# Attention outputs stored undivided with channels on partitions, the division moved to the output projections

**Trace summary.** The page is one execution under the profiler, slowest core; times in us unless marked ns, Lnnn a source line. Parts: engine busy times, 40 slices in busy tenths (PEclk is TensorE's granted clock), DMA queues, the critical chain, the costliest instruction groups (busy, mean ns, idle before and its releaser), DMA issues. The chain is left out here.

```text
span 2491.7 us, 38044 instructions
## 1 busy us (share of the span) xinstructions
PE 2013.8 (81%) x12152; PEld 1344.4 (54%) x12153; DVE 1491.4 (60%) x4189; ACT 1063.8 (43%) x2354; POOL 391.5 (16%) x469
## 2 busy tenths in 40 slices
PE   5888569999999969539999999978106999999633
PEld 3444245555555446325555555547105998999522
DVE  3888567887887345137777877626433444454244
ACT  0112116666666723105666666642123333333233
POOL 0000011111111134111111111100381000000360
PEclk8999859999999989858999999988557999999876
DMA  2555474555555047564555544224483111111442
GB/s 112 171 171 164 157 151 102 108 114 112 111 120 120 10 151 226 175 170 129 156 153 152 140 110 114 60 66 135 156 280 100 49 44 51 51 42 46 150 137 68
DMA packets 228698, 300.97 MB, mean 121 GB/s; under 512 B 89760, under 2 KB 169632, under 8 KB 227024
## 3 DMA queue, kind: packets, MB, share of 16 engines
q1 hardware_dynamic: 218192, 265.51, 38.9%
q0 software_dynamic: 8064, 27.47, 3.2%
q10 hardware_dynamic: 2304, 6.29, 1.1%
HBM read 184.69 MB, written 113.25 MB: 120 GB/s over the span
## 5 line engine op out<-in xcount | busy, mean ns | idle before, releaser
L1807 ACT ACTIVATE a_p<-a_st 128x512 f32<-128x512 f32 (+3 forms) x1536 | 680.5, 495 | 399.0 <-PE a_st L1842 384.6
L1736 DVE CUSTOM_DVE_ANT_0 a_kept<-a_r,mask 128x128 f32<-128x128 f32 (+3 forms) x1024 | 455.2, 485 | 147.0 <-PE a_r L1824 147.0
L1842 PE MATMUL a_st<-a_q,a_k 98*128 98x512 f32 (+3 forms) x1536 | 526.8, 384 | 17.3 <-DMA a_q<-a_mrow 6.1
L1824 PE MATMUL a_r<-a_k,a_q 96*128 96x512 f32 (+3 forms) x1536 | 455.0, 375 | 104.9 <-DMA a_k<-k_high 96.3
L1842 PEld LDWEIGHTS a_st<-a_q,a_k 98*128 98x128 f32 x1536 | 283.3, 190 | 239.5 <-ACT a_p L1807 175.0
L1824 PEld LDWEIGHTS a_r<-a_k,a_q 96*128 96x128 f32 x1536 | 292.7, 200 | 184.5 <-DMA a_k<-k_high 97.1
L1739 DVE TENSOR_REDUCE a_mx<-a_r 128x1 f32<-128x512 f32 x512 | 329.2, 685 | 84.5 <-PE a_r L1824 80.4
L1861 PE MATMUL a_o<-a_p,a_v 128*32 128x512 f32 (+3 forms) x3072 | 338.7, 514 | 0.0
L1718 POOL TENSOR_SCALAR_AFFINE_SELECT a_p<-a_p 128x512 f32<-128x512 f32 x256 | 162.4, 634 | 946.8 <-ACT a_p L1807 946.8
L1271 ACT ACTIVATE ex_gelu<-ex_h,bb 128x256 f32<-128x256 f32 x320 | 125.2, 474 | 126.0 <-PE ex_h L1213 126.0
L1213 PE MATMUL ex_h<-ex_xh,w_high 128*128 128x256 f16 x640 | 175.2, 274 | 0.2 <-issue 0.2
(11 more groups left out here) (182 smaller groups left out, 2354.1 us busy)
## 6 DMA issues: line engine op xcount, KB each, us to landing
a_q<-q_high SPq DMA_DIRECT2D x240, 128.0 KB, 3.5
a_k<-k_high SPq DMA_DIRECT2D x240, 128.0 KB, 3.6
sw<-w_dram SPq DMA_DIRECT2D x16, 1024.0 KB
a_k<-k_low SPq DMA_DIRECT2D x120, 128.0 KB, 3.9
a_q<-q_low SPq DMA_DIRECT2D x120, 128.0 KB, 3.9
sorted_rows<-a_zeros POOLq DMA_DIRECT2D x8, 1280.0 KB, 6.5
ex_xc<-sorted_rows SPq DMA_DIRECT2D x40, 256.0 KB, 2.8
expert_rows<-ex_yc SPq DMA_DIRECT2D x40, 256.0 KB, 2.2
```

Source lines behind the costliest of these rows:

```text
L1736: nc.vector.tensor_tensor_reduce(kept[:, n % BANKS, 0:width], scores, mask[:, 512 - width:512], 1.0, 3 * MASKED, ALU.add, ALU.max, best).t ...
L1807: nc.scalar.activation(prob[:, h, u % KEPT, 0:width], ps_st[s % 3][:, 0:width], ACT.Exp, scale=scale / copies).then_inc(p_ready, 1)
L1824: return nc.tensor.matmul(ps[e][:, 0:width], part_of(0, g, h, 0, depth)[:, qt * P:(qt + 1) * P], part_of(1, g, h, 0, depth)[:, k0 * P:k0 * ...
L1842: nc.tensor.matmul(ps_st[s % 3][:, 0:width], part_of(1, g, h, 0, depth + 2)[:, j * P:(j + 1) * P], part_of(0, g, h, 0, depth + 2)[:, q0:q0 ...
```

**Starting point.**

| what | us |
|---|---|
| median of 3 runs (lowest, highest) | 2498.55 (2490.66, 2498.63) |
| profiled execution, its own time | 2493.53 |
| profiled execution, span | 2491.7 |
| TensorE, VectorE, ScalarE, GpSimd busy | 2013.8, 1491.4, 1063.8, 391.5 |
| TensorE busy from 500 to 780 us, in attention 1 (280 us) | 277.22, granted clock 1.00 |
| TensorE busy from 1300 to 1500 us, in attention 2 (200 us) | 197.83, granted clock 1.00 |
| VectorE: first addition to the projection behind attention 1, last split of keys in that stage | 891.02, 1038.04 |
| VectorE: first addition to the projection behind attention 2, last copy of logits | 1663.18, 1752.08 |

**Computes.**

```python
att = softmax(where(causal, q @ k.T * scale, -inf))   # each head
o = att @ v                                           # attention 1: through l2o and cproj, with biases
x1 = x + layernorm(proj1(o))
n1 = layernorm(x1)
# attention 2 on n1, then
h = layernorm(n1 + o2 @ w_o) * g1 + b1
probs = softmax(h @ wg)                               # routes tokens to experts
```

**Modification.** The attentions no longer turn and divide their outputs. Sixteen columns of ones take the place of one, so that each head's block of 32 partitions holds 16 channels and the sum 16 times; ScalarE's copy of the bank is stored as it is, to a tensor of twice the size with channels as rows. The stage between the attentions loads channels and sums as two tiles with channels on partitions, and VectorE takes the reciprocal of the sums and multiplies, which makes oT; TensorE's transposes and ScalarE's copies of them are gone. In the stage after attention 2 VectorE takes the reciprocal and GpSimd multiplies; that stage is also unrolled, has its statistics in two buffers, normalises on ScalarE instead of VectorE, and has a new order of work.

```diff
 # attention
-            nc.gpsimd.memset(vh[:, :, :, HD, :], 1.0).then_inc(one_column, 1)
-            nc.gpsimd.memset(vh[:, :, :, HD + 1:, :], 0.0).then_inc(one_column, 1)
+            nc.gpsimd.memset(vh[:, :, :, HD:, :], 1.0).then_inc(one_columns, 1)
...
             def store(g, qc):
-                sp.wait_ge(r_free, event_of_output[g, qc] + 1)
+                sp.wait_ge(o_taken, 2 * g + qc + 1)
                 b, hg = divmod(g, H // GROUP)
-                dst = os[2 * b + qc][:, :, hg * GROUP * HD:(hg + 1) * GROUP * HD]
-                sp.dma_start(dst, ob[:, qc].rearrange("p q h d -> p q (h d)")).then_inc(stored[qc], 16)
+                sp.dma_start(os[2 * b + qc, hg * GROUP:(hg + 1) * GROUP], oT[:, qc, :]).then_inc(stored[qc], 16)
...
-            def normalise(g, qc):
...
-                nc.vector.reciprocal(recip[:, qc], o[:, :, :, HD]).then_inc(recip_ready, 1)
...
-                nc.vector.tensor_tensor(ob[:, qc], o[:, :, :, 0:HD], recip[:, qc].unsqueeze(3).to_broadcast([P, 4, 4, HD]), ALU.mult).then_inc(
-                    r_free, 1)
...
             def take_output(g, qc):
                 act.wait_ge(pv_done, UNITS * g + (4 if qc == 0 else UNITS))
                 if g > 0:
-                    act.wait_ge(r_ready, event_of_output[g - 1, qc] + 1)
+                    act.wait_ge(stored[qc], 16 * g)
                 nc.scalar.copy(oT[:, qc, :], ps_o[:, :]).then_inc(o_taken, 1)
...
-            def turn_output(g, qc):
...
-                    last = nc.tensor.transpose(ps_r[n % BANKS][:, q * P:(q + 1) * P], oT[:, qc, q * P:(q + 1) * P], ident)
...
 # between_attentions
-                    sp.dma_start(oc[:, c % 2], os[c]).then_inc(o_in[c % 2], 16)
+                    for cc in range(CC):
+                        heads = os[c, cc * H // CC:(cc + 1) * H // CC]
+                        sp.dma_start(oc[:, c % 2, cc, :], heads[:, 0:HD, :]).then_inc(o_in[c % 2], 16)
+                        sp.dma_start(sums[:, c % 2, cc, :], heads[:, HD:2 * HD, :]).then_inc(sums_in[c % 2], 16)
...
+            def take_oT(c):
+                k = c % 2
+                dve.wait_ge(o_in[k], 16 * CC * (c // 2 + 1))
+                dve.wait_ge(sums_in[k], 16 * CC * (c // 2 + 1))
+                if c > 0:
+                    dve.wait_ge(oT_ready, CC * c)
+                    dve.wait_ge(y_ready, 2 * c)
+                nc.vector.reciprocal(shares[:, :, :], sums[:, k]).then_inc(shares_ready, 1)
+                dve.wait_ge(shares_ready, c + 1)
+                for cc in range(CC):
+                    nc.vector.tensor_tensor(oT[:, cc, :], oc[:, k, cc, :], shares[:, cc, :], ALU.mult).then_inc(oT_ready, 1)
...
+            take_oT(0)
             for c in range(2):
+                take_oT(c + 1)
                 take_y(c)
                 invert(c, Y)
             normalise_x1(0)
...
                     take_y(c + 2)
+                if c + 3 < chunks:
+                    take_oT(c + 3)
                 low(c, 0)
                 if c + 2 < chunks:
                     invert(c + 2, Y)
...
-            def turn_o(c):
...
 # after_attentions
+        @block.gpsimd
...
+                    nc.gpsimd.tensor_tensor(oT[:, cc, :], oc[:, k, cc, :], shares[:, k, cc, :], ALU.mult).then_inc(oT_ready, 1)
...
+            def invert_sums(c):
...
+                nc.vector.reciprocal(shares[:, k], sums[:, k]).then_inc(shares_ready, 1)
...
+            invert_sums(0)
+            invert_sums(1)
+            take_y(0)
+            scale_and_shift(0)
+            for c in range(chunks):
+                if c + 2 < chunks:
+                    invert_sums(c + 2)
+                apply_gain(c)
+                if c > 0:
+                    take_logits(c - 1)
+                if c + 1 < chunks:
+                    take_y(c + 1)
+                    scale_and_shift(c + 1)
+            take_logits(chunks - 1)
...
+            def normalise(c):
...
+                    nc.scalar.activation(yn[:, j], y[:, j], ACT.Identity, bias=shift[:, k, j:j + 1], scale=rstd[:, k, j:j + 1]).then_inc(yn_ready, 1)
...
 # build
-    os = internal("attended", [2 * B, P, NT, C])
+    os = internal("attended", [2 * B, H, 2 * HD, CH])
```

More of the change, by code:

```diff
@@ L523, in between_attentions @@
     ps_p = [t.psum(f"mi_p{n}", [P, CH]) for n in range(4)]
-    oc = t.sbuf("mi_o", [P, 2, NT, C])
+    oc = t.sbuf("mi_o", [P, 2, CC, CH])
+    sums = t.sbuf("mi_sums", [P, 2, CC, CH])
+    shares = t.sbuf("mi_shares", [P, CC, CH])
+    shares_ready = t.sem("mi_shares_ready")
     xc = t.sbuf("mi_x", [P, 2, NT, C])
@@ L537, in between_attentions @@
     vt = t.sbuf("mi_v", [P, 2, NT, C])
-    names = ("turned", "oT_ready", "y_ready", "y_used", "nT_ready", "n_turned", "p_ready", "hi_ready", "lo_ready", "v_ready", "v_used",
+    names = ("oT_ready", "y_ready", "y_used", "nT_ready", "n_turned", "p_ready", "hi_ready", "lo_ready", "v_ready", "v_used",
              "yn_ready", "x1_ready", "n1_ready")
-    turned, oT_ready, y_ready, y_used, nT_ready, n_turned, p_ready, hi_ready, lo_ready, v_ready, v_used, yn_ready, x1_ready, \
+    oT_ready, y_ready, y_used, nT_ready, n_turned, p_ready, hi_ready, lo_ready, v_ready, v_used, yn_ready, x1_ready, \
         n1_ready = (t.sem("mi_" + n) for n in names)
     stats_done, var_ready, std_ready, rstd_ready = ([t.sem(f"mi_{n}{k}") for k in range(2)] for n in ("stats", "var", "std", "rstd"))
-    o_in, x_in, x1_left, n1_left, v_left = ([t.sem(f"mi_{n}{k}") for k in range(2)] for n in ("o_in", "x_in", "x1_left", "n1_left", "v_left"))
+    o_in, sums_in, x_in, x1_left, n1_left, v_left = ([t.sem(f"mi_{n}{k}") for k in range(2)] for n in ("o_in", "sums_in", "x_in", "x1_left", "n1_left", "v_left"))
     out_left = [[t.sem(f"mi_out_left{r}{k}") for k in range(2)] for r in range(4)]
@@ L557, in load_o @@
                     if c >= 2:
-                        sp.wait_ge(turned, CC * (c - 1))
-                    sp.dma_start(oc[:, c % 2], os[c]).then_inc(o_in[c % 2], 16)
+                        sp.wait_ge(oT_ready, CC * (c - 1))
+                    for cc in range(CC):
+                        heads = os[c, cc * H // CC:(cc + 1) * H // CC]
+                        sp.dma_start(oc[:, c % 2, cc, :], heads[:, 0:HD, :]).then_inc(o_in[c % 2], 16)
+                        sp.dma_start(sums[:, c % 2, cc, :], heads[:, HD:2 * HD, :]).then_inc(sums_in[c % 2], 16)
             def load_x(c):
@@ L695, in take_transposed @@
                     nc.scalar.copy(dst[:, cc, :], ps_t[cc][:, :]).then_inc(done, 1)
[L697 to L700, removed]
             def high(c, r):
@@ L707, in high @@
                 nc.scalar.copy(out[:, k, r, 0, :], ps_p[r][:, :]).then_inc(hi_ready, 1)
-            take_oT(0)
-            take_oT(1)
             deviation(0, Y)
-            take_oT(2)
             deviation(1, Y)
@@ L725, in _ @@
                     high(c, r)
-                if c + 3 < chunks:
-                    take_oT(c + 3)
                 if c >= 2:
@@ L740, in turn @@
                     last.then_inc(done, 1)
-            def turn_o(c):
[L743 to L748, removed]
             def turn_n1(c):
                 pe.wait_ge(n1_ready, NT * (c + 1))
-                pe.wait_ge(oT_ready, CC * min(c + 3, chunks))
                 if c > 0:
@@ L788, in values @@
                         last.then_inc(v_ready, 1)
-            turn_o(0)
             project(0)
-            turn_o(1)
             project(1)
-            turn_o(2)
             for c in range(chunks):
@@ L799, in _ @@
                 queries_and_keys(c)
-                if c + 3 < chunks:
-                    turn_o(c + 3)
                 values(c)
@@ L809, in after_attentions @@
     ps_l = t.psum("af_l", [P, NT, E])
-    oc = t.sbuf("af_o", [P, 2, NT, C])
+    oc = t.sbuf("af_o", [P, 2, CC, CH])
+    sums = t.sbuf("af_sums", [P, 2, CC, CH])
+    shares = t.sbuf("af_shares", [P, 2, CC, CH])
     nc1 = t.sbuf("af_n", [P, 2, NT, C])
@@ L817, in after_attentions @@
     hc = t.sbuf("af_h", [P, 2, NT, C])
[L818 to L826, removed]
+    stats = t.sbuf("af_stats", [P, 2, NT, 6])
+    mv = t.sbuf("af_mv", [P, 2, NT, 2])
+    std = t.sbuf("af_std", [P, 2, NT])
+    rstd = t.sbuf("af_rstd", [P, 2, NT])
+    shift = t.sbuf("af_shift", [P, 2, NT])
+    names = ("shares_ready", "oT_ready", "y_ready", "y_used", "stats_done", "var_ready", "std_ready", "rstd_ready", "shift_ready", "yn_ready",
+             "yg_ready", "h_ready", "h_turned", "hT_ready", "l_ready", "l_used")
+    shares_ready, oT_ready, y_ready, y_used, stats_done, var_ready, std_ready, rstd_ready, shift_ready, yn_ready, yg_ready, h_ready, h_turned, \
+        hT_ready, l_ready, l_used = (t.sem("af_" + n) for n in names)
+    o_in, sums_in, n_in, h_left = ([t.sem(f"af_{n}{k}") for k in range(2)] for n in ("o_in", "sums_in", "n_in", "h_left"))
     ident, eps = const(cst, "ident"), const(cst, "eps")
@@ L832, in after_attentions @@
     over_tiles = lambda a: a.unsqueeze(1).to_broadcast([P, NT, C])
+    chunks = 2 * B
     with nc.Block() as block:
```

(193 more changed lines are left out.)

**Effect.** Run time went up by 1.7%.

The changed kernel takes 2537.80 us (median of 4 runs, 2531.44 to 2543.93), against 2496.14 us before: a ratio of 1.017, with a 95% interval of 1.0136 to 1.0203. The change made the kernel some 42 us slower. The profiled execution took 2543.93 us, about 6 us above that median; its span is 2542.2 us against 2491.7 us.

The account below looks back on a forecast made before the run. TensorE was taken to set the pace inside the attentions, the VectorE-GpSimd chain between them. Terms: -38 in the attentions, +30 between them, +19 after attention 2, sum +11, giving 2509 us, range 2480 to 2532.

Parts of the forecast that it names:

- The mechanism: In the two stages behind the attentions: sums repeated in 16 rows make each chunk's reciprocal 128x1024, so division comes back dearer.
- the direction: Whole kernel against the one before: chances 0.24 faster, 0.24 within 0.3%, 0.52 slower.
- the saving in the attentions: Both attentions: 256 output transposes (42.0 us of TensorE) go, saving about 38 us together.
- the filling between the attentions: Before the chunk loop between the attentions: reciprocal and products add some 10 us.
- the stage behind attention 2: After attention 2: plus 3 us for six chunks, less at the end, one reciprocal more in the filling; plus 19 us.
- The price of a reciprocal: VectorE in both stages: some 6.4 ns an element, so 6.7 us for 1024, eight times in each stage.
- The steady loop between the attentions: Chunks of 15.0 us: reciprocal and two products on the VectorE-GpSimd chain add about 8.1 us for each of 5 chunks.
- The end of that stage: End of the stage between the attentions, where stores lag: can give back about 20 us.
- The forecast's way to the other side: Both stages hide the reciprocal if it costs half per element: about 2470 us; faster had chance 0.24.

**Why the forecast of a small loss missed a larger one.**

The main cause of the slowdown is the 16 reciprocals of 128x1024. They took 6.55 us each, and with plain copies in their place, at the same positions and with the same waits, the kernel took 2491.8 us instead of 2537.8, no longer different from the 2490.2 us of the kernel before beside it (ratio 0.9992, interval 0.997 to 1.0015). They are so long because each head's sum stands in 16 rows: the same 64 sums a partition and chunk, if spread without repeats, became 1024 elements a partition, and this engine spent 6.4 ns on each. For 64 elements that would be some 0.6 us, an estimate from the times of 4 and 32 elements; no kernel here ran it.

The mechanism and the direction were forecast, the direction with a chance of little more than a half (0.52); the sum, +11 us, was mis-sized (measured +42 by the medians, +50 between the profiled executions), and the time fell beyond the upper end of the range, 2532 us. Three terms failed: the saving in the attentions (by 14.6 us), the filling between the attentions (13.9 us) and the stage behind attention 2, above all its filling (9.6 us). Together they make up 38 of the 39 us by which the forecast sum fell short of the profiled executions. Filling here means the time from the last copy of an attention until the loop of chunks runs. Term by term:

- **The price of a reciprocal** was right: 6.7 us from two short ones (174 ns for 4 elements, 354 for 32), 6.55 measured.
- **The steady loop between the attentions** was right: the reciprocal and its products were put on the chain between VectorE and GpSimd, with +8.1 us for each of 5 chunks, and the period rose from 15.0 to 22.8 us, +38.4 us for the five. Moving the reciprocal into the time in which VectorE waits for GpSimd did not help (2535.7 us): the wait for x1 vanished and waits for TensorE and ScalarE took its place.
- **The end of that stage**, where late stores lag behind, gave back 22.4 us (20 was said). This end varies: with unchanged code it took 59.7 us in one profiled execution and 52.8 us in another.
- **The saving in the attentions** is the first step that failed: 38 us was said, 23.4 measured. It was read from the busy time of the transposes (42.0 us), 64 blocks of four with 0.66 us each; but the next product starts 0.41 us after a block's start, so 64 blocks hold TensorE for only 26.2 us. A group of four heads got 0.78 us shorter (32.46 to 31.68), not 1.31. Issuing each block twice in the kernel before cost 0.87 us a group of eight more transposes, so their price is 0.1 us each, from one start to the next, and hardly anything of the saving was lost to other waits. The Trainium skill ("Perfetto Trace Analysis", section "Identifying the Most-Contended Engine") says that matmul busy time is no good measure of how close a kernel is to the roofline, its peak rate, because pipelined instructions look smaller in the trace. Here busy time misled about a price, and the other way: 0.66 us busy for a block that holds the engine for 0.41 us.
- **The filling between the attentions** is the second: 10 us was said, 23.9 measured. With copies in place of the reciprocals it grew by only 6.6 us, so 17.3 us belong to the reciprocals. That is three of them on the path, each 5.85 us longer than its copy (17.5 us), where the forecast allowed for little more than one. VectorE's timeline shows them one after another:

```profile
877.70 6.55 DVE L655 RECIPROCAL mi_shares<-mi_sums 128x1024 f32<-128x1024 f32 x1 [50.60 <-DMA mi_sums<-attended]
...
891.89 6.55 DVE L655 RECIPROCAL mi_shares<-mi_sums 128x1024 f32<-128x1024 f32 x1 [6.31 <-PE mi_y L768]
...
906.45 6.55 DVE L655 RECIPROCAL mi_shares<-mi_sums 128x1024 f32<-128x1024 f32 x1 [3.09 <-PE mi_y L768]
```

  They did not overlap TensorE's projections: the second waits 6.31 us for the first chunk's projection, because one buffer for the products serves all chunks and that wait stands ahead of the reciprocal, and the third waits another 3.09 us. TensorE had been idle before the first projection, which took 6.12 us; in this stretch (878 to 925 us) its granted clock was 0.61 on average, mostly the lower of its two levels. That is not new, though: in the kernel before the first projection took 5.70 us, at 0.68 from 876 to 913 us.
- **The stage behind attention 2** is the third: 19 us was said, 28.6 measured. The loop came out as said (13.5 us a chunk, 13.6 measured, 19.7 us in six chunks), but partly by luck: the terms given (7.5 us of VectorE's work, less 1.4 for the normalisation, plus 6.7 for the reciprocal) add up to 12.8 us, and the measured period holds 0.94 us that VectorE's addition of b1 gained beside GpSimd's products, which no term named. What failed is the filling, for which one reciprocal was counted: it grew by 11.8 us, since two reciprocals now stand ahead of the first addition and the second one began late, after a wait of 1.94 us for its sums. With copies in their place it still grew by 5.5 us, with a wait of 7.88 us for those sums. The end of the stage gave back only 2.9 us.

The forecast's way to the other side, about 2470 us if a long reciprocal cost half as much, was out of reach as well: with copies at a tenth of the price the kernel still took 2491.8 us. That the kernel with copies is no faster than before, although the attentions are, has its reason in the stage between them. It took 190.3 us there without any reciprocal, against 172.6. Without the loads of the repeated sums as well the kernel took 2478.9 us and the stage 184.5; what is left is a longer filling (7.0 us) and the copy and products on VectorE's chain (a period of 16.9 us against 15.0). How much of the 12.9 us between these two kernels falls into the stage stays open: the profiled executions put 5.8 us there, and unchanged code varied by 5.5 us in that stage.

**What to carry to other kernels.**

Moving a division past a layout change multiplies it by every repeat in the new layout: count the elements a partition, multiply by the measured price of the operation, and look for the place where the sums lie without repeats before dividing. On a pipelined engine, price what is taken away by the distance from its start to the next instruction's start, not by the busy sum of its row. Count how many of the new instructions stand one after another before a loop is under way, not only how many a chunk has inside it. And where a chain through several engines leaves little slack on any of them, as here, moving one long instruction along it may only move the wait.

**What the runs showed of the hardware.**

VectorE and GpSimd delayed each other where both had two operands in SBUF. Behind attention 2 VectorE's addition of b1 (128x1024) took 2.16 us in the six chunks in which GpSimd's products had begun before it, and 1.22 us in the last two, which have no products beside them. Two products of GpSimd took 4.28 us there, and 2.48 us in the first chunk, when VectorE stood idle until 1691.02 us. VectorE's multiplication just ahead, which began before the products, was not delayed (1.16 us). The reciprocal, with one input, does not disturb GpSimd: between the attentions GpSimd's addition that makes x1 took 2.34 us inside a reciprocal (906.45 to 913.00 us), and 2.35 us while VectorE waited for it. The timeline after:

```profile
906.45 6.55 DVE L655 RECIPROCAL mi_shares<-mi_sums 128x1024 f32<-128x1024 f32 x1 [3.09 <-PE mi_y L768]
908.48 2.34 POOL L630 TENSOR_TENSOR mi_x<-mi_x,mi_yn 128x1024 f32<-128x1024 f32 x1 [0.15 <-POOL mi_yn L624]
...
923.26 2.35 POOL L630 TENSOR_TENSOR mi_x<-mi_x,mi_yn 128x1024 f32<-128x1024 f32 x1
...
1689.24 2.48 POOL L879 TENSOR_TENSOR af_oT<-af_o,af_shares 128x512 f32<-128x512 f32 x2 [19.95 <-DVE af_shares L888]
...
1775.77 1.16 DVE L919 TENSOR_TENSOR af_yg<-af_yn,constants 128x1024 f32<-128x1024 f32 x1
1775.98 4.28 POOL L879 TENSOR_TENSOR af_oT<-af_o,af_shares 128x512 f32<-128x512 f32 x2 [9.36 <-DVE af_shares L888]
1776.96 2.16 DVE L924 TENSOR_TENSOR af_h<-af_yg,constants 128x1024 f32<-128x1024 f32 x1
...
1786.41 1.22 DVE L924 TENSOR_TENSOR af_h<-af_yg,constants 128x1024 f32<-128x1024 f32 x1
```

So 0.94 us a chunk went to that, for six chunks. In the kernel with copies in place of the long reciprocals an addition of b1 began ahead of the products in one chunk; there it took its 1.22 us, and the products became longer:

```profile
1712.28 1.22 DVE L924 TENSOR_TENSOR af_h<-af_yg,constants 128x1024 f32<-128x1024 f32 x1
1712.70 3.17 POOL L879 TENSOR_TENSOR af_oT<-af_o,af_shares 128x512 f32<-128x512 f32 x2 [8.78 <-PE af_y L975]
```

The Trainium skill ("SBUF — State Buffer", section "🔬 SBUF: two separate sides") explains it by a pair of ports that the two engines lock against each other when VectorE has two inputs in SBUF and GpSimd reads there too; the instruction that starts first holds the pair to its end. The traces agree in that the one that began first kept its time and the other became longer, and that the reciprocal, with one input, does not disturb GpSimd; whether the cause is that lock no run here shows.

A copy of 128x1024 from SBUF to SBUF took 0.70 us on VectorE, where an addition of that size took 1.22 us and the reciprocal 6.55 us.
